# A two-layer decoder on eight cores: keys as weights, masks first, a shorter choice of experts, new orders of work

### What does this kernel compute?

```python
x = _layernorm(x + _L0_attn_ref(...))    # 32 heads of 8, causal, ALiBi, softmax
x = _layernorm(x + _L0_xattn_ref(...))   # 8 groups, softmax over the other axis
x = _layernorm(x + _L0_ffn_ref(...))     # 704 wide, silu(gate) * up
x = _layernorm(x + _L1_attn_ref(...))    # linear attention with decay, 16 heads
x = _layernorm(x + _L1_xattn_ref(...))   # rmsnorm, masked softmax, sigmoid gate
x = _layernorm(x + _L1_ffn_ref(...))     # base + two of eight experts of rank 16

# L0_attn: scores
scores = einsum('bhqd,bhkd->bhqk', q, k) / sqrt(D)
scores = where(causal, scores, -10000.0) + alibi * m
probs = softmax(scores)
# L1_ffn: the choice
logits = einsum('btd,ed->bte', x, router_w)
topk_vals, topk_idx = top_k(softmax(logits), 2)
topk_vals = topk_vals / topk_vals.sum(axis=-1, keepdims=True)
Ax = einsum('nd,erd->ner', x_flat, lora_A)
expert_out = einsum('ner,ne,eor->no', Ax, w_dense, lora_B) * 2
```

### What was edited?

In layer 0 the causal and ALiBi masks are laid into PSUM before the products (`begin_with_mask`), and the waits for the operands come after them. In the `P` stages keys are the weights, and the queries, spread by GpSimd (`l0_qz`), are what moves: four products of 512 columns in place of sixteen of 128. The `S` stages of both layer-0 attentions have products of 512 columns in place of 256. The choice of experts marks the two largest logits with `match_replace` in place of indices, takes a tanh of every logit on ScalarE, makes the ranks transposed (`m_g`), with the logits a second time, and transposes the weights of the experts rather than the scaled ranks. `l1_qkv` and `c_qg` are split in two stages each, statistics of two norms have stages of their own, all orders and banks are new, products of zeros go from 41 to 26, and two large weights may be under way.

```diff
+MW = D + E * R + PAD + E
...
 
 PE_ORDER = """
-l0_qk0.0:01*9 l0_qk1.0:23 l0_S0.0:46 l0_vv.1:0 l0_qk0.1:13 l0_qk1.1:45 l0_mx0.0:6 l0_vv.0:7 l0_S1.0:02 l0_P0.0:64 l0_mx1.0:2*4 l0_P1.0:06 l0_S0.1:24
-l0_V0a.0:0 l0_V0b.0 l0_S1.1:46 l0_V1a.0 l0_V1b.0 l0_mx0.1:1 bias.0:2 l0_P0.1:40 l0_o.0:3 l0_mx1.1:2*1 l0_P1.1:64 x0_S0.0:20 l0_V0a.1:6 l0_V0b.1
-l0_V1a.1 l0_V1b.1 x0_S1.0:40 c_kv.0:7 x0_mx0.0:6 x0_P0.0:20 l0_o.1:6 x0_mx1.0:7 x0_P1.0:24 x0_S0.1:60*2 x0_V0.0:4 x0_V1.0 x0_S1.1:26 x0_mx0.1:5*2
-c_kv.1:0 x0_P0.1:46 x0_mx1.1:1 x0_P1.1:20 m_w.0:4 x0_V0.1:5 f_xT.0:6 x0_V1.1 f_gu1.0:7 f_gu0.0:2 f_xT.1:5 f_gu0.1:0*1 f_gu1.1:5 f_o.0:2 f_o.1:3
-l1_xT.0:2 l1_qkv.0:05 l1_xT.1:4*1 l1_P0.0:26 l1_qkv.1:05 l1_V0a.0:4 l1_P0.1:26 l1_V0b.0 l1_o.0:5*3 l1_V0a.1:4 l1_V0b.1 c_xT.0:6 l1_o.1:7 c_qg.0:54
-c_S0.0:62 c_xT.1:0 c_f.0:1 c_f.1:4*1 c_qg.1:01 c_S0.1:26 c_mx.0:4 c_P0.0:04 c_mx.1:2*2 c_P0.1:06 c_V0a.0:3 c_V0b.0 c_V0a.1:2*3 c_V0b.1 c_o.0:3*1
-c_o.1:6*3 m_xT.0:7 m_a.0:2*3 m_xT.1:3 m_a.1:7*1 m_x.0:6*1 m_b.0:3*1 m_x.1:2*2 m_o.0 m_b.1:3 m_o.1
+l0_qk0.0:01*7 l0_S0.0:24*1 l0_qk1.0:06 l0_qk0.1:17 l0_qk1.1:23 l0_S1.0:40 l0_mx0.0:6 l0_vv.1:7 l0_vv.0:6 l0_S0.1:42 l0_P0.0:60 bias.0:4 l0_mx1.0:5
+l0_P1.0:62 l0_S1.1:40 l0_V0a.0:6 l0_V0b.0 l0_V1a.0 l0_V1b.0 l0_mx0.1:7*1 l0_P0.1:02 l0_o.0:7*1 l0_mx1.1:6 l0_P1.1:42 x0_S0.0:60 l0_V0a.1:4 l0_V0b.1
+l0_V1a.1 l0_V1b.1 x0_S1.0:62 x0_mx0.0:5 c_kv.1:0 x0_P0.0:46 l0_o.1:1 x0_mx1.0:2*2 x0_P1.0:40 x0_S0.1:26 x0_V0.0:4 x0_V1.0 x0_mx0.1:5*1 x0_S1.1:62
+x0_P0.1:04 m_w.0:2 x0_mx1.1:3 x0_P1.1:06 c_kv.0:3 x0_V0.1:4 x0_V1.1 f_xT.0:5 f_gu0.0:6 f_xT.1:3 f_gu1.0:4 f_gu0.1:0 f_gu1.1:3 f_o.0:5 f_o.1:4
+l1_xT.0:5 l1_qk.0:0 l1_vv.0:3 l1_xT.1:4 l1_P0.0:60 l1_qk.1:4 l1_vv.1:2 l1_V0a.0:3 l1_P0.1:60 l1_V0b.0 l1_o.0:2*2 l1_V0a.1:3 l1_V0b.1 c_xT.0:0*1
+l1_o.1:1 c_q.0:2 c_f.0:3 c_xT.1:0 c_S0.0:64 c_f.1:1*1 c_q.1:0*1 c_gt.1:3 c_S0.1:64 c_mx.0:1 c_P0.0:20 c_mx.1:4*3 c_P0.1:62 c_V0a.0:5 c_V0b.0
+c_V0a.1:4 c_V0b.1 c_gt.0:5*1 c_o.0:2*1 c_o.1:3 m_xT.0:2*1 m_a.0:4*2 m_g.0:5 m_xT.1:2 m_x.0:3 m_a.1:6 m_g.1:2 m_b.0:7 m_x.1:5 m_b.1:4 m_o.0 m_o.1
 """
...
 POOL_ORDER = """
-own.0 l0_k0.0 own.1 l0_k1.0 l0_k0.1 l0_k1.1 xb0.0 xb0.1 l0_ln.0 l0_ln.1 w_n0.0 x0_ln.0 x0_ln.1 f_ln.0 f_ln.1 xb1.0 xb1.1 w_n1.0 c_rms.0 l1_ln.0
-c_rms.1 l1_ln.1 c_ln.0 c_ln.1 m_ln.0 m_ln.1
+own.0 l0_qz0.1 l0_qz0.0 l0_qz1.0 xb0.0 xb0.1 l0_qz1.1 own.1 l0_ln.0 l0_ln.1 x0_ln.0 w_n0.0 x0_ln.1 f_ln.0 f_ln.1 xb1.1 w_n1.0 xb1.0 c_rms.0 c_rms.1
+l1_ln.1 l1_ln.0 c_ln.0 c_ln.1 m_ln.0 m_ln.1
 """
 SP_ORDER = """
-x_qk.0 x_qk.1 t_s.0 w_v.0 load_r.0 t_k.0 w_p.0 load_r.1 w_dn.0 w_gu0.0 load_m.0 w_o1.0 w_kvc.0 w_gu1.0 w_m.0 w_qv1.0 w_qgc.0 w_decay.0 load_m.1 out.0
+x_qk.0 t_s.0 x_qk.1 load_r.0 t_k.0 w_v.0 load_r.1 w_p.0 w_dn.0 w_gu0.0 load_m.0 w_o1.0 w_kvc.0 w_gu1.0 w_m.0 load_m.1 w_qv1.0 w_qgc.0 w_decay.0 out.0
 out.1
 """
...
-AHEAD = 1
+AHEAD = 2
...
-                elif stage in ("l0_k0", "l0_k1"):
+                elif stage in ("l0_qz0", "l0_qz1"):
                     k = int(stage[-1])
 
-                    wait_freed(pool, w, f"l0_qk{k}", 1)
-                    nc.gpsimd.tensor_tensor(kz[u][:, 4 * k:4 * k + 4, :], ks[u][:, k, :].unsqueeze(1).broadcast_to([128, 4, 128]),
-                                            head8.unsqueeze(2).broadcast_to([128, 4, 128]), ALU.mult).then_inc(kz_ready[u], 1)
+                    wait_freed(pool, w, f"l0_qk{k}")
+                    nc.gpsimd.tensor_tensor(kz[u][:, 4 * k:4 * k + 4, :], qt[u][:, k, :].unsqueeze(1).broadcast_to([128, 4, 128]),
+                                            head8.unsqueeze(2).broadcast_to([128, 4, 128]), ALU.mult).then_inc(qz_ready[u], 1)
...
                 elif stage == "m_a":
 
+                    slot = wait_full(act, w, "m_g")
+                    wait_use(act, w, rstd_ready, NORM_USE["c"])
                     wait_use(act, w, gap_ready, 1)
-                    wait_use(act, w, half_factor_ready, 2)
-                    nc.scalar.activation(st[u][:, 20:22], st[u][:, 18:20], ACT.Tanh, scale=st[u][:, 17:18]).then_inc(half_gap_ready[u], 1)
-                elif stage == "m_b":
+                    nc.scalar.activation(st[u][:, 42:50], at_bank(slot)[:, 128:128 + E], ACT.Tanh, bias=st[u][:, 18:19], scale=st[u][:, 12:13])\
+                      .then_inc(bank_free[slot], 1)
+                elif stage == "m_g":
 
                     slot = wait_full(act, w, stage)
-                    nc.scalar.activation(gb[u][:, 128:256], at_bank(slot)[:, 0:128], ACT.Copy).then_inc(bank_free[slot], 1)
+                    nc.scalar.activation(gb[u][:, 0:128], at_bank(slot)[:, 0:128], ACT.Copy).then_inc(ranks_ready[u], 1)
...
                     s = wait_full(dve, w, "m_a")
-                    logits = at_bank(s)[:, E * R:E * R + E]
+                    logits = at_bank(s)[:, PAD:PAD + E]
                     link(nc.vector.max(st[u][:, 24:32], logits))
-                    nc.vector.tensor_tensor(st[u][:, 18:20], st[u][:, 24:26], st[u][:, 25:23:-1], ALU.subtract).then_inc(gap_ready[u], 1)
-                    link(nc.vector.max_index(ix[u][:, :], st[u][:, 24:32], logits))
-                    link(nc.vector.tensor_copy(st[u][:, 32:34], ix[u][:, 0:2]))
-                    link(nc.vector.tensor_tensor(st[u][:, 40:56].rearrange("p (i e) -> p i e", i=2), iota8.unsqueeze(1).broadcast_to([128, 2, E]),
-                                                 st[u][:, 32:34].unsqueeze(2).broadcast_to([128, 2, E]), ALU.is_equal))
+                    wait_use(dve, w, half_factor_ready, 2)
+                    nc.vector.scalar_tensor_tensor(st[u][:, 18:19], st[u][:, 24:25], st[u][:, 25:26], st[u][:, 17:18], ALU.add, ALU.mult).then_inc(gap_ready[u], 1)
+
+                    link(nc.vector.memset(st[u][:, 26:32], 0.0))
+                    link_freed(nc.vector.match_replace(st[u][:, 64:64 + PAD + E], st[u][:, 24:32], at_bank(s)[:, 0:PAD + E], TAKEN), w, "m_a")
+                    nc.vector.tensor_scalar(st[u][:, 34:42], st[u][:, 64 + PAD:64 + PAD + E], TAKEN, None, ALU.is_equal).then_inc(chosen_ready[u], 1)
+                elif stage == "m_t":
+
+                    wait_freed(dve, w, "m_g")
+                    wait_use(dve, w, chosen_ready, 1)
+                    nc.vector.scalar_tensor_tensor(by_rank(wx[u][:, :]), spread(st[u][:, 42:50]), 1.0, spread(st[u][:, 34:42]), ALU.add, ALU.mult)\
+                      .then_inc(spread_ready[u], 1)
                 elif stage == "m_b":
 
-                    s = place(w, "m_a")
-                    wait_use(dve, w, half_gap_ready, 1)
-                    chosen = st[u][:, 40:56].rearrange("p (i e) -> p i e", i=2)
-                    link(nc.vector.scalar_tensor_tensor(chosen, st[u][:, 20:22].unsqueeze(2).broadcast_to([128, 2, E]), 1.0, chosen, ALU.add, ALU.mult))
-                    link(nc.vector.tensor_tensor(st[u][:, 56:64], st[u][:, 40:48], st[u][:, 48:56], ALU.add))
-                    nc.vector.tensor_tensor(gb[u][:, 0:128].rearrange("p (e r) -> p e r", e=E),
-                                            at_bank(s)[:, 0:E * R].rearrange("p (e r) -> p e r", e=E),
-                                            st[u][:, 56:64].unsqueeze(2).broadcast_to([128, E, R]), ALU.mult).then_inc(bank_free[s], 1)
+                    wait_use(dve, w, ranks_ready, 1)
+                    s = wait_full(dve, w, "m_b")
+                    nc.vector.tensor_tensor(gb[u][:, 128:256], at_bank(s)[:, 0:128], gb[u][:, 0:128], ALU.mult).then_inc(bank_free[s], 1)
...
-            def add_mask(slots, mask, full):
+            def begin_with_mask(slots, mask):
 
                 for rows in range(4):
                     for g in range(4):
-                        ins = nc.tensor.matmul(bank(slots, g)[32 * rows:32 * rows + 32, :], group(identb, g)[:, 32 * g:32 * g + 32],
-                                               group(mask, g)[:, rows, :].unsqueeze(1).broadcast_to([32, 4, 128]),
-                                               start=False, stop=True, skip_group_check=True)
-                        if full and rows == 3 and g % 2:
-                            ins.then_inc(bank_full[slots[g // 2]], 1)
+                        nc.tensor.matmul(bank(slots, g)[32 * rows:32 * rows + 32, :], group(identb, g)[:, 32 * g:32 * g + 32],
+                                         group(mask, g)[:, rows, :].unsqueeze(1).broadcast_to([32, 4, 128]),
+                                         start=True, stop=False, skip_group_check=True)
 
             def flat(keys, g, first, n):
                 return group(keys, g)[:, first:first + n, :].rearrange("p i n -> p (i n)")
@@ -878,20 +894,22 @@
             def queries0(w, stage):
 
                 k, slots, u = int(stage[-1]), quad(w, stage), w.u
-                for i in (0, 2):
-                    for g in range(4):
-                        nc.tensor.matmul(bank(slots, g)[:, 128 * i:128 * i + D], group(qb[u], g)[:, k, :], flat(kzb[u], g, 4 * k + i, 2),
-                                         start=(i == 0), stop=False, skip_group_check=True)
-                add_mask(slots, alibi_qk, True)
```

(103 more changed lines are left out.)

57 lines of the change are left out of this document (26 added, 31 removed).

### What did one profiled run look like?

One profiled execution on the slowest core, in us unless ns is written; L12 is line 12 of the kernel. 1 busy time (PEld: TensorE's weight loads), 2 busy tenths in 40 slices (PEclk: granted clock), 3 DMA queues, 4 the chain that ended last, 5 costly groups with the idle time before them and its releaser, 6 DMA issues.

```text
span 114.5 us, 3497 instructions; the slowest of 8 cores (112.4 to 114.5 us)
## 1 busy us (share of the span) xinstructions
PE 101.3 (88%) x1479; PEld 74.2 (65%) x1479; DVE 76.8 (67%) x155; ACT 45.2 (40%) x97; POOL 30.5 (27%) x70
## 2 busy tenths in 40 slices
PE   6989966999979989989999998999999978999920
PEld 2569524557657657766989986987676657555710
DVE  0079563498489779960896587667845890998581
ACT  5055461831770882396008531212125438302200
POOL 8915689004200020430010001740056000006030
PEclk9999998599999999999999999999999999999999
DMA  3999715427356365173000000000000000000002
GB/s 93 260 246 301 267 41 167 119 115 268 53 216 185 87 243 112 77 246 135 0 0 6 0 0 0 3 6 0 0 0 6 0 0 6 0 0 0 6 0 92
DMA packets 3041, 9.61 MB, mean 84 GB/s; under 512 B 593, under 2 KB 1106, under 8 KB 2898
## 3 DMA queue, kind: packets, MB, share of 16 engines
q1 hardware_dynamic: 3026, 9.38, 26.4%
HBM read 9.12 MB, written 0.26 MB: 82 GB/s over the span
## 4 chain that ended last, share of the span: by engine, by line
PE 67%; POOL 7%; DMA 6%; DVE 6%; ACT 4%; issue 4%; SPq 1%; POOLq 1%; ACTq 0%; DVEq 0%
PE psum L853 14%; PE psum L1147 9%; PE psum L846 7%; PE psum L990 7%; DMA xr<-in_xr 6%; PE psum L935 4%; PE psum L1008 3%; POOL own L444 3%; PE psum L833 3%; PE psum L892 3%; PE psum L919 3%; ACT pb L487 3%; POOL kz L455 2%; PE psum L869 2%; PE psum L839 2%
## 5 line engine op out<-in xcount | busy, mean ns | idle before, releaser
L634 DVE TENSOR_REDUCE nh<-psum 128x8 bf16<-128x1024 f32 (+1 forms) x20 | 23.6, 1213 | 6.5 <-PE psum L869 4.5
L402 POOL TENSOR_TENSOR st<-st,start 128x1 f32<-128x1 f32 x14 | 8.2, 587 | 53.0 <-DVE st L642 52.7
L833 PE MATMUL psum<-zeros 128*128 128x512 bf16 x41 | 13.7, 436 | 1.0 <-DVE zeros L597 1.0
L487 ACT ACTIVATE pb<-psum,start 128x1024 f32<-128x1024 f32 x8 | 8.6, 1111 | 7.7 <-PE psum L898 7.7
L1147 PE MATMUL psum<-xt,w_gu 128*128 128x128 f32 x88 | 10.4, 277 | 0.3 <-ACT xt L475 0.3
L1147 PEld LDWEIGHTS psum<-xt,w_gu 128*128 128x128 f32 x88 | 10.0, 192 | 0.8 <-ACT xt L475 0.6
L475 ACT ACTIVATE xt<-psum 128x256 f32<-128x256 f32 x8 | 3.1, 384 | 17.7 <-PE psum L839 17.7
L668 DVE STREAM_TRANSPOSE kz<-psum 128x512 f32<-128x512 f32 x6 | 4.2, 706 | 6.2 <-PE psum L1008 3.4
L487 ACT ACTIVATE pb<-psum 128x1024 f32<-128x1024 f32 x8 | 7.8, 1025 | 0.5 <-PE psum L924 0.4
L990 PE MATMUL psum<-pb,v 128*32 128x128 f32 x192 | 6.9, 288 | 0.8 <-ACT pb L487 0.8
L833 PEld LDWEIGHTS psum<-zeros 128*128 128x128 bf16 x41 | 3.8, 107 | 5.1 <-issue 2.9
(11 more groups left out here) (157 smaller groups left out, 201.0 us busy)
## 6 DMA issues: line engine op xcount, KB each, us to landing
w_gu<-in_w_gu SPq DMA_DIRECT2D x2, 704.0 KB, 4.5
decay<-in_w_decay SPq DMA_DIRECT2D x1, 1024.0 KB, 6.0
dn<-in_w_dn SPq DMA_DIRECT2D x1, 896.0 KB, 11.6
qv<-in_w_qv SPq DMA_DIRECT2D x1, 896.0 KB, 5.6
start<-in_start SPq DMA_DIRECT2D x2, 416.0 KB, 4.4
xr<-in_xr SPq DMA_DIRECT2D x2, 384.0 KB, 8.7
kvo<-in_w_kvc SPq DMA_DIRECT2D x1, 768.0 KB, 4.9
wm<-in_w_m SPq DMA_DIRECT2D x1, 520.0 KB, 4.2
```

The lines of the kernel that those rows point to most:

```text
L402: nc.gpsimd.tensor_tensor(st[w.u][:, factor:factor + 1], st[w.u][:, held:held + 1], minus_half, ALU.pow).then_inc(rstd_ready[w.u], 1)
L487: nc.scalar.activation(pb[:, p, :], at_bank(s), ACT.Exp, bias=bias, scale=scale).then_inc(bank_free[s], 1)
L634: nc.vector.tensor_reduce(dst, at_bank(s).rearrange(dims, **kw), AX.X, ALU.max, negate=True).then_inc(bank_free[s], 1)
L833: nc.tensor.matmul(at_bank(first)[:, 0:512], zeros, zeros.unsqueeze(1).broadcast_to([128, 4, 128]), start=True, stop=True, skip_group_chec ...
```

### How long did it take before?

| | us |
|---|---|
| median of 3 runs (116.43 to 117.95) | 117.85 |
| profiled execution's own time | 116.41 |
| its span, slowest core | 114.5 |
| spans of the eight cores | 112.4 to 114.5 |
| TensorE busy, 1479 instructions | 101.3 |
| VectorE busy | 76.8 |
| ScalarE busy | 45.2 |
| GpSimd busy | 30.5 |
| TensorE's share of the chain that ended last | 67% |

### Did it help?

The kernel now needs 3.3% less time.

The changed kernel took 113.63 us (median of 4 runs, 113.14 to 115.04) against 117.48 us for the kernel before in the same comparison (4 runs). The ratio is 0.967, 95% interval 0.9575 to 0.9765: 3.85 us, or 3.3%, faster. Some executions of any kernel here are slower, with one core or a whole die late; ratios leave them out, medians hold them. The profiled execution itself took 113.75 us, with a span of 111.8 us; its TensorE executed 1352 product instructions in place of 1479 and was busy 98.6 us in place of 101.3 us.

The account below looks back on a forecast made before the run. The prediction took TensorE to set the time, with GpSimd holding the chain before 18 us. Its terms summed to 6.0 us, held back to 5.4 us: 117.85 us less 5.4 gives 112.4 us, range 109.8 to 115.3.

Parts of the forecast that it names:

- The start: Start of layer 0: GpSimd spreads queries directly after `own.0`, masks precede the wait, `xr` loads earlier; about 2.5 us saved.
- Keys as weights: Layer 0 key products: four wide in place of sixteen narrow, about 0.86 us for 1.14 us; 1 us over four stages.
- half the instructions for the estimates: Query score estimates: half their instructions go, estimated to save 0.5 us together.
- The zero products: Products of zeros on TensorE fall from 41 to 26, up to 0.215 us each; many fill waits, so 1.0 us saved.
- The last block: Tail: two VectorE steps and a ScalarE copy leave the path, fewer zero products, against more logit products; 1.0 us saved.
- Two large weights under way: Loads of large weights: should add little, because those stretches wait for no transfer.
- The way to the other side: Both attentions: TensorE waits for VectorE's maxima, missing zero products leave the clock low; ends at 119 us; slower 0.03.

### Why was the prediction right, and where its terms were not?

The forecast was 112.4 us in a range of 109.8 to 115.3 us, from a gain of 5.4 us; the kernel took 113.63 us, a gain of 3.85 us (ratio 0.967). The direction held because TensorE does set the time (67% of the chain that ended last before, 75% after). The terms of the sum mostly did not hold: one was too low, one had the wrong sign, one had the right size for a reason that is not there, and 0.8 us came from a part that had no term. That the total still came near is partly luck.

**The main cause of the gain.** TensorE has less to do and stands idle less, in three places. First, in layer 0 the last value product (the last product of the first attention, probabilities times values) came 2.3 us earlier in the two profiles compared (31.07 us for 33.40 us, median of the cores; 32.04 us in a profile of the changed kernel on another chip). The orders move about 2.2 us of work into time in which TensorE had waited or multiplied zeros. Second, with the fifteen products of zeros put back the kernel was 2.0 us slower by the ratios (116.60 us for 114.31 us), so about half of the gain hangs on them. Third, the masked attention of layer 1 became 0.8 us shorter. The last block gave 0.35 us back.

The new orders only pay with the wide products: with the products made narrow again, and nothing else changed, the kernel took 119.3 us where the changed one took 114.3 us on the same chip, and all eight cores paused, for up to 4.05 us in sum, in the middle of runs of products. Each of these pauses stands where a block of 256 of TensorE's instructions ends, and TensorE went on 1.1 to 1.6 us after the fetch of a block had ended: it had run out of program. The kernel before used up its instructions as fast at that time, with one weight under way, and paused on two cores only, for 0.58 us at most. What the wide products are worth in the old orders was not measured by itself. The new code in the old orders, with the 41 products of zeros, was as fast as the kernel before (ratio 0.9998), but it holds the new choice of experts, and its last block took 8.55 us for 6.74 us; some 1.3 us must have been won ahead of it, estimated from the median core's spans.

**The start, forecast at 2.5 us.** It was said that TensorE waited for GpSimd, whose spreading of a tile stood behind own work of the second batch. The size nearly fits what layer 0 gained, but the reason does not: with that own work put back ahead, no core waited for GpSimd there, and the last value product of layer 0 moved by 0.24 us. In the new order TensorE has other work at that time. The first value product came no earlier (20.59 us for 20.23 us): the chain at the start now goes through VectorE's first maxima (2.36 us) and its spreading of keys (1.33 us). The wait of the slowest core was also no measure for all: it was 1.93 us there and 0.34 to 0.90 us on the others. In the chain of that core 80% of the time behind 18 us is TensorE's work, less than the "nearly the whole" that the forecast started from. On the slowest it cost more than itself, for the granted clock behind it was 0.50 from 20 to 22 us.

**Keys as weights, forecast at 1.0 us, and half the instructions for the estimates, at 0.5 us.** Both were mis-sized. The wide form was set at 0.86 us, by the rate of one full-height pass divided among four row groups; it takes 1.07 us, so 0.03 to 0.07 us less than the narrow one, four times. The estimates take 0.33 us with four products as with eight. What the form did save by its own time was not foreseen: laying on the maxima takes 0.22 us behind the products, where behind the masks it took 0.34 us, four times. The Trainium skill, "TensorEngine Tiling (Array Packing)", Key Properties, says that a change of tiling mode drains the engine. Masks are tiles of 32 by 32 and the two others of 32 by 128, so with the masks first there is no change of mode between the products and the maxima, and the trace agrees with it. The true worth of the wide form in the new orders, not running TensorE short of program, was in no term.

**The zero products, forecast at 1.0 us.** The size was too low and the place unknown: with the fifteen put back the kernel was 2.0 us slower by the ratios. The five in the last block cost 0.94 us, the one in the feed-forward part 0.2 us; those in the masked attention only filled waits. The three in layer 0 showed nothing in one profile, and the remaining 0.8 us or so is not located.

**The last block, forecast 1.0 us shorter.** This step failed. It became 0.35 us longer. Fewer zero products helped it, as forecast, but the shorter choice is shorter only on VectorE. With the old choice put into the new orders the block took 6.22 us, with the new one 7.09 us: TensorE has 5.53 us of products in it for 4.14 us. Products of 14 and 8 columns and those of the ranks cost 0.35 to 0.59 us for four instructions, where four with 136 columns had done all in 0.70 us. The prediction named this cost and gave it no number.

**Two large weights under way, forecast to add little.** With one under way the kernel took 113.6 us for 114.3 us, within the error. The forecast is not refuted, but its reason, that those stretches wait for no transfer, left out the fetches of TensorE's own program: with two weights under way one of them began 2.9 to 4.2 us after TensorE had passed the end of a block, with one 1.1 us after it.

**The way to the other side.** Of the two things that were to give the gain back, a low clock for want of zeros did not come: the cores' mean clock was 0.985 or more in both kernels. Longer waits for VectorE's maxima did not come either: TensorE stood idle for them 0.2 us on the slowest core, for 0.4 us before. The masked attention, which had no term, gave 0.8 us; as the zeros put back did nothing there and the new code in the old orders took 17.72 us for 17.88 us before, some 0.7 us of it is order. By what wait in particular was not followed up.

### What carries over to other kernels?

When several parts of a change are tried, take each out by itself, and look at every stretch of the run that results: here the new code in the old orders was as fast as the old kernel, and yet one part of it had won some 1.3 us and another had lost 1.8 us. A wait seen on one core in the chain is worth at most what its engine could not do in the meantime, and other cores may not have it. Where a stream of small products is dense, count instructions too: sixteen narrow products took only 0.03 to 0.07 us more than four wide ones, but with them, in the new orders, the kernel was 5.0 us slower, because TensorE came to the end of a block of its program before the next was there. Large loads at the same time put the fetches off, so look at both.

### What did the runs show of the hardware?

TensorE can stop for 0.1 to 3.7 us in the middle of a run of products that wait for nothing, where a block of its program ends. All 45 such pauses in ten profiles came after 443 or 444, 699, 955 or 956, 1211, or 1468 recorded instructions, so 256 apart, and between 18.5 and 45 us, while the weights were loaded; in that time the program came in blocks of 16 KB, mostly 5 to 8 us apart. TensorE went on 1.1 to 1.6 us after a block had landed, in all 45; a fetch took mostly 0.9 to 1.2 us. The second fetch began 1.1 us after TensorE had passed the first of these places with one large weight under way, and 2.9 to 4.2 us after it with two (medians of the cores, the same products and orders). The chain of core 1 in the repeated run of the changed kernel shows a mild case (start us, us, what):

```profile
25.87 0.40 PE psum L887 x6
26.27 1.35 issue
27.62 0.42 PE psum L887 x10
28.04 1.07 PE psum L912 x8
```

Here the granted clock stayed at 1.00, and the key products behind the pause take their usual 1.07 us. After the pause of 3.70 us, in the kernel with narrow products, it was at a mean of 0.62 over the next 4 us, and the key products took 2.02 us for 1.10 us. In the kernel with the choice by index a single core with a pause of 1.57 us was at a granted clock of 0.50 from 30 to 36 us and ended at 114.9 us, the others between 109.4 and 110.5 us. On eight cores such an event on one is the time of all.

The f32 products of few columns here did not get cheaper with fewer columns: four instructions of 8 columns took 0.35 us (0.09 us each), and four of 14 columns, behind others on TensorE, the same 0.35 us; four of 136 columns took 0.70 us.
